# A graph layer on one core: first chunk of six tiles, x turned from blocks by VectorE, the mean taken out of the weights

### What is the reference?

```python
def _L0_gnn_ref(x, adj, w):                 # x: layernorm of (3327, 512), adj (3327, 3327), w (512, 512)
    A = adj + jnp.eye(adj.shape[0])
    d_inv_sqrt = jax.lax.rsqrt(jnp.sum(A, axis=1))
    A_hat = A * d_inv_sqrt[:, None] * d_inv_sqrt[None, :]
    return jax.nn.elu((A_hat @ x) @ w)

x = x + _L0_gnn_ref(_layernorm(x), adj, w)
# then a mixture of experts on layernorm(x): a router (512 -> 256 -> 8, softmax, top 2 of 8),
# and for each expert gelu(x @ we1 + be1) @ we2 + be2 with 512 -> 1024 -> 512, added to x
```

### What was edited?

The first chunk takes six tiles: four as before, and two (the side tiles) through buffers and splits of their own, with their sums in banks 6 and 7. Then come four chunks of four tiles and two of two. x is loaded a second time, as blocks of 32 by 128 elements, and VectorE turns it in 32 by 32 blocks; TensorE's transposes of x and VectorE's normalization fall away. The mean is taken out of the weights (the column means of w, a product with ones on TensorE, are subtracted from w), and the inverse deviation is multiplied into the scale of z. Weights are loaded in an order of rows that fits the turn. TensorE does 16 transposes of the identity at its start. The loads are issued in another order, and the stages of the router's pairs are placed anew.

```diff
-NCH = -(-NP // CW)
+SIDE = 2
+SIZES = [CT] * 5 + [2, 2]
+BASE = [sum(SIZES[:c]) + SIDE * (c > 0) for c in range(len(SIZES))]
+NCH = len(SIZES)
+assert BASE[-1] + SIZES[-1] == NT
 RING = 4
+SIDE_RING = 4
+WARM = 16
 X_RING = 3
+XB_RING = 4
...
+        def on_side(j):
+            return CT <= j < CT + SIDE
+
         def bank_no(t):
-            return t % N_SUM
+            if t < CT + SIDE:
+                return t if t < CT else BG + t - CT
+            return t - BASE[-1] if t >= BASE[-1] else (t - SIDE) % N_SUM
...
+        starts = [(0, 0), (0, 9), (0, 18), (1, 3), (1, 14), (2, 0), (2, 12), (3, 0), (3, 12), (4, 0), (4, 6), (5, 0),
+                  (6, 0)]
+        pair_at = {p: last_unit(c) + v for p, (c, v) in enumerate(starts)}
...
+                    sp.wait_ge(mv_done, j - X_RING + 1)
                 sp.dma_start(x_in[:, j % X_RING, :], x[j * P:(j + 1) * P, :]).then_inc(x_ld[j % X_RING], 16)
+
+            def load_blocks(j):
+
+                if j >= XB_RING:
+                    sp.wait_ge(nt_ready, j - XB_RING + 1)
+                for b in range(PLANES):
+                    sp.dma_start(x_b[b * PP:(b + 1) * PP, j % XB_RING, :].rearrange("y (g w) -> y g w", g=PLANES),
+                                 x[j * P:(j + 1) * P, b * PW:(b + 1) * PW]
+                                 .rearrange("(g y) w -> y g w", y=PP)).then_inc(xb_ld[j % XB_RING], 16)
+
+            def load_side(j):
+
+                if j >= SIDE_RING:
+                    sp.wait_ge(side_done, j - SIDE_RING + 1)
+                sp.dma_start(b_raw[:, j % SIDE_RING, :],
+                             adj_t[j * P:(j + 1) * P, CW:CW + SIDE * P]).then_inc(b_ld[j % SIDE_RING], 16)
...
+            load_blocks(0)
+            for d in range(DC):
+                sp.dma_start(w_raw[:, d, :], w.rearrange("(p c) n -> c p n", c=DC)[d]).then_inc(w_ld[d], 16)
             load_x(0)
+            load_unit(0)
+            load_rows(0)
+            load_side(0)
+            load_blocks(1)
             load_x(1)
-            for d in range(DC):
-                sp.dma_start(w_raw[:, d, :], w[d * P:(d + 1) * P, :]).then_inc(w_ld[d], 16)
-            load_x(2)
-            for it in range(-4, NT):
-                load_unit(it + 4)
-                if X_RING <= it + 6 < NT:
-                    load_x(it + 6)
-                if 0 <= it + 3 < NT:
+            for it in range(-3, NT):
+                if it + 4 < NT:
+                    load_unit(it + 4)
+                if 1 <= it + 2 < NT:
+                    load_side(it + 2)
+                if it + 5 < NT:
+                    load_blocks(it + 5)
+                    load_x(it + 5)
+                if 1 <= it + 3 < NT:
                     load_rows(it + 3)
                 if it == 0:
...
+                link(pool.tensor_tensor(rs[:, j, 1:2], pk[:, k, 1:2], ln_pow[:, 1:2], ALU.pow))
+                pool.wait_ge(rstd_done, j + 1)
+                pool.tensor_tensor(z_scale[:, j, :], rs[:, j, 0:1], rs[:, j, 1:2], ALU.mult).then_inc(dinv_done, 1)
...
+            def side_split(j):
+
+                act.wait_ge(b_ld[j % SIDE_RING], 16 * (j // SIDE_RING + 1))
+                if on_side(j):
+                    act.wait_ge(b_eye, j - CT + 1)
+                act.activation(b_hi[:, j % SIDE_RING, :], b_raw[:, j % SIDE_RING, :],
+                               ACT.Copy).then_inc(b_hi_done, 1)
+
+            nt_split(0)
             for d in range(DC):
-                act.wait_ge(w_ld[d], 16)
+                act.wait_ge(w_mid_done, d + 1)
                 act.activation(w_hi[:, d, :], w_raw[:, d, :], ACT.Copy).then_inc(w_hi_done, 1)
             for it in range(-2, NT):
-                if it + 2 < NT:
+                if 0 < it + 2 < NT:
                     nt_split(it + 2)
                 a_split(it + 2)
+                if it + 2 < NT:
+                    side_split(it + 2)
...
-            def x_norm(j):
-                dve.wait_ge(rstd_done, j + 1)
-                dve.wait_ge(mv_done, j + 1)
+            def turn_blocks(j):
+
+                dve.wait_ge(xb_ld[j % XB_RING], 16 * PLANES * (j // XB_RING + 1))
                 if j >= 2:
-                    dve.wait_ge(nt_ready, j - 1)
-                dve.tensor_scalar(x_n[:, j % 2, :], x_in[:, j % X_RING, :], mv[:, j, 0:1], rs[:, j, 0:1],
-                                  ALU.subtract, ALU.mult).then_inc(xn_done, 1)
+                    dve.wait_ge(z_ready, j - 1)
+                dve.transpose(nt_raw[:, j % 2, :, :].rearrange("p c (g y) -> p g c y", g=PLANES),
+                              x_b[:, j % XB_RING, :].rearrange("p (g x c) -> p g c x", g=PLANES, c=DC))\
+                   .then_inc(nt_ready, 1)
 
             def nt_rest(j):
 
                 dve.wait_ge(nt_hi_done, j + 1)
-                dve.tensor_tensor(nt_lo[:, j % 2, :, :], bank[BN + j % 2][:, :].rearrange("p (c n) -> p c n", c=DC),
+                dve.wait_ge(nt_ready, j + 1)
+                dve.tensor_tensor(nt_lo[:, j % 2, :, :], nt_raw[:, j % 2, :, :],
                                   nt_hi[:, j % 2, :, :].bitcast(F32), ALU.subtract).then_inc(nt_lo_done, 1)
 
+            def side_eye(j):
+
+                part = b_raw[:, j % SIDE_RING, (j - CT) * P:(j - CT + 1) * P]
+                dve.wait_ge(b_ld[j % SIDE_RING], 16 * (j // SIDE_RING + 1))
+                dve.tensor_tensor(part, part, ident[:, :], ALU.add).then_inc(b_eye, 1)
+
+            def side_rest(j):
+
+                dve.wait_ge(b_hi_done, j + 1)
+                dve.tensor_tensor(b_lo[:, j % SIDE_RING, :], b_raw[:, j % SIDE_RING, :],
+                                  b_hi[:, j % SIDE_RING, :].bitcast(F32), ALU.subtract).then_inc(b_lo_done, 1)
+
+            def middle(d):
+
+                dve.scalar_tensor_tensor(w_raw[:, d, :], bank[BM][:, :], -1.0 / D, w_raw[:, d, :],
+                                         ALU.mult, ALU.add).then_inc(w_mid_done, 1)
+
+            def w_rest(d):
+                dve.wait_ge(w_hi_done, d + 1)
+                dve.tensor_tensor(w_lo[:, d, :], w_raw[:, d, :], w_hi[:, d, :].bitcast(F32),
+                                  ALU.subtract).then_inc(w_lo_done, 1)
...
+            turn_blocks(0)
             stats(0)
-            x_norm(0)
+            dve.wait_ge(mean_ready, 1)
+            middle(0)
+            middle(1)
+            nt_rest(0)
+            w_rest(0)
+            middle(2)
+            w_rest(1)
+            middle(3)
+            w_rest(2)
+            w_rest(3)
             stats(1)
             for it in range(-2, NT):
                 if it + 3 < NT:
-                    x_norm(it + 3)
+                    turn_blocks(it + 3)
                 if it == -2:
                     dve.wait_ge(consts, 1)
                     add_eye(0)
                 if it + 4 < NT:
                     stats(it + 4)
-                if it + 2 < NT:
+                if 0 < it + 2 < NT:
                     nt_rest(it + 2)
-                if it == -2:
-                    for d in range(DC):
-                        dve.wait_ge(w_hi_done, d + 1)
-                        dve.tensor_tensor(w_lo[:, d, :], w_raw[:, d, :], w_hi[:, d, :].bitcast(F32),
-                                          ALU.subtract).then_inc(w_lo_done, 1)
+                if it + 3 < NT and on_side(it + 3):
+                    side_eye(it + 3)
                 if on_diagonal(it + 3):
                     add_eye(it + 3)
                 a_rest(it + 2)
+                if it + 2 < NT:
+                    side_rest(it + 2)
...
-            def transpose_n(j):
-                pe.wait_ge(xn_done, j + 1)
-                if j >= 2:
-                    pe.wait_ge(nt_lo_done, j - 1)
+            def column_means():
+
                 for d in range(DC):
-                    last = pe.transpose(bank[BN + j % 2][:, d * P:(d + 1) * P], x_n[:, j % 2, d * P:(d + 1) * P],
-                                        ident[:, :])
-                last.then_inc(nt_ready, 1)
+                    pe.wait_ge(w_ld[d], 16)
+                    last = pe.matmul(bank[BM][:, :], ones[:, :], w_raw[:, d, :], start=d == 0, stop=d == DC - 1)
+                last.then_inc(mean_ready, 1)
...
+            def side(j):
+
+                pe.wait_ge(b_lo_done, j + 1)
+                for i in range(SIDE):
+                    cols = slice(i * P, (i + 1) * P)
+                    last = three(bank[bank_no(CT + i)][:, :], b_hi[:, j % SIDE_RING, cols], b_lo[:, j % SIDE_RING, cols],
+                                 zs[:, j, 0, :], zs[:, j, 1, :], j == 0, j == NT - 1)
+                    if j == NT - 1:
+                        last.then_inc(bank_full, 1)
+                if j < NT - 1:
+                    last.then_inc(side_done, 1)
...
-            transpose_n(0)
-            transpose_n(1)
+            for i in range(WARM):
+                pe.transpose(bank[i % 4][:, 0:P], ident[:, :], ident[:, :])
+            column_means()
             project(0)
             for j in range(NT):
-                if j + 2 < NT:
```

(85 more changed lines are left out.)

### What does the profiler show before the change?

One profiled execution on the slowest core, in us unless ns is written; L12 is line 12 of the kernel. 1 busy time (PEld: TensorE's weight loads), 2 busy tenths in 40 slices (PEclk: granted clock), 3 DMA queues, 4 the chain that ended last, 5 costly groups with the idle time before them and its releaser, 6 DMA issues.

```text
span 1289.2 us, 22501 instructions
## 1 busy us (share of the span) xinstructions
PE 1268.3 (98%) x7363; PEld 1104.2 (86%) x7363; DVE 906.9 (70%) x1640; ACT 731.6 (57%) x1180; POOL 574.1 (45%) x623
## 2 busy tenths in 40 slices
PE   6999999999999999999999999999999999999997
PEld 5888888888888888887898999899899898898996
DVE  6555465655666555566776787978879788897985
ACT  6888842322323233233664676777667675776863
POOL 3334222112222122233432874766667566674751
PEclk9999999999999999999999999999999999999999
DMA  9999965455544455348725968385952886862331
GB/s 356 402 388 389 340 222 135 126 138 157 155 126 143 108 155 161 113 111 264 213 40 159 284 160 253 85 220 160 263 127 58 250 245 186 235 182 48 68 63 27
DMA packets 157654, 235.74 MB, mean 183 GB/s; under 512 B 40672, under 2 KB 88032, under 8 KB 157584
## 3 DMA queue, kind: packets, MB, share of 16 engines
q1 hardware_dynamic: 121632, 175.54, 42.8%
q0 software_dynamic: 22992, 49.87, 17.0%
q10 hardware_dynamic: 12960, 9.44, 2.7%
HBM read 262.55 MB, written 30.96 MB: 228 GB/s over the span
## 4 chain that ended last, share of the span: by engine, by line
PE 93%; DVE 4%; DMA 2%; issue 1%; ACT 0%; POOL 0%; SPq 0%; DVEq 0%; POOLq 0%; ACTq 0%
PE bank L1570 30%; PE bank L1572 30%; PE bank L1571 30%; PE bank L1579 1%; PE bank L1626 1%; DMA x_g<-xln,list_r 1%; DMA row_in<-adj_in 1%; DMA a_raw<-adj_t_in 1%; PE bank L1719 0%; DVE w_lo L1316 0%; PE bank L1606 0%; PE bank L1689 0%; DVE h_lo L1361 0%; DMA x_in<-x_in 0%; DVE a_lo L1136 0%
## 5 line engine op out<-in xcount | busy, mean ns | idle before, releaser
L735 POOL DMA_INDIRECT x_g<-xln,row_x x196 | 237.1, 1210 | 75.2 <-issue 48.0
L1570 PE MATMUL bank<-zs,a_hi 128*128 128x512 f32 x676 | 266.4, 394 | 0.7 <-DVE a_lo L1136 0.7
L1572 PE MATMUL bank<-zs,a_lo 128*128 128x512 f32 x676 | 263.9, 390 | 0.0
L1571 PE MATMUL bank<-zs,a_hi 128*128 128x512 f32 x676 | 263.3, 390 | 0.0
L1570 PE MATMUL bank<-xe_hi,w_hi 128*128 128x256 f32 x832 | 232.7, 280 | 0.9 <-DVE xe_lo L1329 0.6
L1572 PE MATMUL bank<-xe_hi,w_lo 128*128 128x256 f32 x832 | 230.2, 277 | 0.0
L1571 PE MATMUL bank<-xe_lo,w_hi 128*128 128x256 f32 x832 | 230.2, 277 | 0.0
L975 ACT ACTIVATE a_hi<-a_raw 128x512 fp32r<-128x512 f32 (+1 forms) x182 | 107.7, 597 | 145.0 <-PE bank L1572 92.5
L1010 ACT ACTIVATE w_hi<-w_raw 128x1024 fp32r<-128x1024 f32 x124 | 129.3, 1059 | 104.6 <-PE bank L1572 104.6
L1136 DVE TENSOR_TENSOR a_lo<-a_raw,a_hi 128x512 fp32r<-128x512 f32 (+1 forms) x182 | 116.2, 645 | 99.4 <-ACT a_hi L975 98.9
L1570 PE MATMUL bank<-w_hi,h_hi 128*128 128x512 f32 x472 | 185.7, 394 | 0.0
(11 more groups left out here) (225 smaller groups left out, 2219.6 us busy)
## 6 DMA issues: line engine op xcount, KB each, us to landing
w_raw<-we_in SPq DMA_DIRECT2D x248, 512.0 KB
row_in<-adj_in SPq DMA_DIRECT2D x52, 832.0 KB, 7.0
a_raw<-adj_t_in SPq DMA_DIRECT2D x156, 256.0 KB, 3.0
x_in<-x_in SPq DMA_DIRECT2D x52, 256.0 KB, 4.5
be_sb<-be_in POOLq DMA_DIRECT2D x31, 256.0 KB, 6.1
out_rows<-x_in POOLq DMA_DIRECT2D x26, 256.0 KB, 3.1
xln<-x_n ACTq DMA_DIRECT2D x18, 256.0 KB, 2.5
x_p<-xln ACTq DMA_DIRECT2D x72, 64.0 KB, 5.1
```

The lines of the kernel that those rows point to most:

```text
L735: pool.indirect_dma_start(out=x_g[:, b, jj, g * PW:(g + 1) * PW], out_offset=None, in_=xln_part[:, :], in_offset=bass.IndirectOffsetOnAxis ...
L1570: pe.matmul(dst, a_h, b_h, start=start, stop=False)
L1571: pe.matmul(dst, a_h, b_l, start=False, stop=False)
L1572: return pe.matmul(dst, a_l, b_h, start=False, stop=stop)
```

### How long did it take before?

| | before |
|---|---|
| profiled execution's time / its span | 1291.28 us / 1289.2 us |
| TensorE matmuls busy | 1268.3 us (98%) |
| VectorE / ScalarE / GpSimd busy | 906.9 (70%) / 731.6 (57%) / 574.1 us (45%) |
| from 50 to 100 us: TensorE, VectorE, ScalarE busy | 50.00, 28.18, 43.51 us |
| queue q1, all loads of SyncE | 121632 packets, 175.54 MB, 42.8% of 16 engines |
| queue q10, turned rows of the router | 12960 packets, 9.44 MB, 2.7% of 16 engines |
| chain that ended last | PE 93%, DVE 4%, DMA 2% |
| granted clock | 0.999 |

### What happened to the run time?

The edit cost 5.3% of the run time.

The changed kernel took 1362.54 us (median of 4 runs, 1358.29 to 1363.77) against 1292.78 us before: the ratio is 1.0533, with a 95% interval of 1.0506 to 1.056. It is 70 us slower.

What follows compares the result with a forecast made beforehand. The prediction took TensorE to bound the kernel where the change acts: -10.1 us of turns and -1.5 us at the start make -11.6 us, against +3 us of DMA, so about -8.5 us: 1285 us, 8 in 10 between 1274 and 1299.

Steps and rivals of the forecast that it cites:

- The side tiles' matmuls move into the first chunk: First chunk: 36.2 us of sum matmuls move in from later chunks, netting to nothing; an iteration becomes 6.96 us.
- 377 GB/s are needed and 382 were moved: First chunk's DMA: 2.62 MB an iteration needs 377 GB/s; costlier 512 B packets would make it 7.1 us, +3 us.
- The slower way that was named: First chunk's loads: 43 ns per new packet, iteration 7.6 us, +17 - 11.6 us, 1299 us; any slower kernel had chance 0.16.
- VectorE and ScalarE have room: First chunk: VectorE, busy 56%, gets turn and side splits inside 6.96 us; ScalarE was busy 87%; neither should bind.
- 104 turns fall away: TensorE's turns of x removed: from the second iteration on, 23 times 0.44 us = 10.1 us saved on the path.
- The start comes 1.5 us sooner: Start: first rows of adj land about 1.5 us sooner, with 3.5 MB issued up to their end, not some 4.2 MB.

### Why was the prediction wrong?

The forecast was 1285 us, 8 us faster, and the kernel became 70 us slower. The matmul side of it held; the loads' side did not.

**The main cause: the first chunk is no longer bound by TensorE, but by its loads, in two layers.** An iteration of the first chunk takes 9.00 us where its 30 matmuls need 6.96 us, and the chunk ends 55 us later than the same work did.

- **A load that is issued too late.** The loads of the two side tiles are issued two row tiles ahead, in program order behind a load of rows of adj, and that one waits until ScalarE has summed an earlier half. ScalarE takes the side tile before it makes zs (the scaled product that the sums read) and sums on. That closes a loop: row sums 1.6 us, issue 0.8 us, side tile landing some 5 us, zs 0.7 us. ScalarE waited 81.8 us for side tiles, and TensorE 44.2 us for zs. Of these 44.2 us one single wait is 13.4 us: for row tile 4 VectorE must add the identity to the side tile an iteration before ScalarE splits it, and stood 15.0 us for its load. With only the issue of the side loads moved one iteration sooner both went (TensorE waited 4.4 us for zs), and the kernel took 1331.3 us in place of 1362.5 us. No run tells the worth of the one wait from that of the loop.
- **Loads that land on 32 partitions.** The blocks of x come in four loads of 64 KB for each row tile, each to 32 partitions. With the side loads sooner, the rate from 50 to 150 us was 332 GB/s at a full share; with the same number, size and order of loads and packets spread over all 128 partitions it was 384 GB/s, the half row loads behind them landed in 7.0 in place of 9.6 us, and the kernel took 1309.5 us in place of 1331.3 us. (x is then not laid out for the turn, so its results are other numbers. Whole rows of x on 32 partitions are not laid out for it either and took 1332.4 us in one run, so that is not the gain.) The Trainium skill states a rule that fits, in "SBUF — State Buffer", section "Door 1: The DMA port swizzle": partitions 0 to 31 reach 8 of 16 ports, with an asymptote of about 218 GB/s. The traces agree in direction: 258 to 280 GB/s in the windows of 2 us where the rate dips, which hold other loads too. That the destination counts is shown; that the ports are the reason is not.

Together the two edits gave back 53 us of the 70. Spreading the blocks alone gave back only 5 us (1357.7 us), as the first loop then still sets the pace.

**The side tiles' matmuls move into the first chunk, which nets to nothing, and an iteration becomes 6.96 us.** Right as a floor: with both edits the iteration was 6.94 us and TensorE never idle from 50 to 150 us. Wrong as what happens, since the changed kernel did not reach the floor.

**377 GB/s are needed and 382 were moved, so the DMA about suffices; if the packets of 512 B cost more than their bytes, an iteration takes 7.1 us, 3 us in all.** This is the step that failed: it took 9.00 us, and the chunk lost 55 us. The need was right: with the blocks spread and the side loads sooner the DMA did move 384 GB/s. But a rate seen with 128-partition loads was taken over to loads that reach 32, and a rate says nothing of when a load may be issued. The slower way that was named, a price of 43 ns for each small packet and 1299 us, had the side right but the mechanism wrong: with 2 KB packets to the same 32 partitions the kernel took 1359.5 us, and with the side loads sooner 1332.4 us against 1331.3 us (the 2 KB times are of one run each), so packets of 512 B cost nothing here that can be seen.

**VectorE and ScalarE have room, so neither should bind.** By their work they did not: from 50 to 150 us they were busy 48 and 56 us of 100. But ScalarE's order of work, side tile ahead of zs ahead of row sums, is part of the loop. Busy shares do not show that.

**104 turns fall away, 10.1 us of them on the path.** They did fall away, and with both edits an iteration is its 30 matmuls and nothing more. That gain is real but was spent at the start: see next.

**The start comes 1.5 us sooner, as fewer bytes stand ahead of the first rows of adj.** It came 10 us later. The first product of the sums starts at 31.00 us in the changed kernel and at 20.78 us in the one before. The rows themselves were no sooner, though 0.8 MB less was issued up to their end (the forecast had 0.7): the second half landed at 14.9 us, as before. And the path no longer ran over them but over x. In the changed kernel the second tile of x comes behind eight block loads, the weights, the first tile of x, a tile of the transposed adj, two half rows and a side tile, and was issued at 10.09 us (chain of waits; the last line is from TensorE's timeline):

```profile
10.09 7.47 DMA x_in<-x_in
17.57 0.70 DVE stat L1175
...
18.40 1.04 DVE nt_raw L1183
...
19.72 0.63 ACT a_hi L1030
...
20.65 1.06 ACT row_in L1003
...
25.10 0.79 PE L1669 MATMUL bank<-w_hi,nt_hi 128*128 128x512 f32 x1 [7.08 <-DVE nt_lo L1191]
```

VectorE does the statistics of that tile before it turns the tile's blocks and before it adds the identity to the first tile of adj, which ScalarE waits for ahead of its first row sums. They began at 20.56 us, where the kernel before began them at 12.92 us, and ScalarE's split of the second turned tile stands behind them. So the projection of the second tile waits for a load that it doesn't need (TensorE waited 7.1 us for nt_lo), and after the wait TensorE ran at a granted clock of 0.50 from 20 to 30 us, the lower of its two levels, 1.2 GHz. In the kernel with both the side loads sooner and the blocks spread, the sums began at 29.75 us, 9.0 us late; less the 10.1 us of turns its first chunk should have ended 1 us early, and it ended 2.2 us late (207.4 against 205.2 us), with 2 us of TensorE's idle time between 30 and 50 us.

**No term for the rest of the kernel.** The experts' code did not change, but from its first transposes to its last store's start it took 683.8 us against 672.6 us. One wait of 2.1 us, for h_lo behind a gather that landed late, and the clock of 0.83 in the 10 us around it, are part of it. The 256-column matmuls were also longer throughout, 280 against 277 ns on average. Six variants of the changed kernel took 679 to 682 us there, with and without such a wait. So some 7 us come with the change whatever the first chunk does; why, no run here tells, and it stays open. Another 5.8 us lie between the first chunk and the experts, 3.8 us of it four waits of TensorE for a_lo. With the first chunk back at four tiles and the router's pairs starting where they did before, there was one such wait of 0.7 us, as in the kernel before, so these waits come with the new chunks or the new places of the pairs; which of the two was not tried.

These two stretches are also what stays when the first chunk is mended. With both edits the profiled execution is 19 us longer than the one before: 2 us at the end of the first chunk, 10 us from there to the experts (416.3 against 406.2 us) and 7 us in the experts.

### What carries over to other kernels?

When a load is added to a queue that issues in program order, follow the loop it closes: what the issue ahead of it waits for, how long it takes to land, and whether the engine that takes it is the one that frees the queue. A rate in GB/s that suffices says nothing of that; one more iteration of lead was worth 31 us here. Check the lead against every engine that takes the load: VectorE took two side tiles an iteration ahead of ScalarE, and that cost one wait of 13.4 us.

Judge a new load also by the partitions it reaches, since a narrow one held up the wide ones behind it here: a DMA share above 1.1 at a rate that falls from some 390 to 270 GB/s is how that looked in windows of 2 us. And work taken off TensorE at the price of a second copy of the input pays only if the start, where the queue is already full, doesn't lose as much: here 10.1 us were saved and 10.2 us lost.

### What did the runs show of the hardware?

- Four loads of 64 KB in each iteration, to 32 partitions in place of 128, lowered the mean rate of the whole queue from 384 to 332 GB/s; they are a tenth of its bytes. Their packet size, 512 B or 2 KB, made no difference (332 and 331 GB/s with the side loads sooner).
- The second limit was hidden behind the first. The side loads sooner alone gave 31 us, the blocks spread alone 5 us, both together 53 us.
- The same experts' code took 6 to 11 us longer in 673 us after a change in an earlier stage, with 256-column matmuls 2 to 3 ns longer on average; not explained.
